# Token tiles loaded first, the split of the first weight tiles dealt out anew, and masked products turned by DMA as 16-bit halves

### Which function is being tuned?

```python
xn = _layernorm(x)                                   # x: 4 x 512 x 1024
# first net (A): half of the gates are set to zero, per token
s = silu(einsum('bsh,ih->bsi', xn, w_gate))          # I = 2752
_, idx = top_k(-abs(s), I // 2)                      # the I/2 smallest magnitudes
s = s.at[rows, idx].set(0.0) * einsum('bsh,ih->bsi', xn, w_up)
s = einsum('bsi,hi->bsh', s, w_down)
# second net (B)
g = silu((silu(xn @ W_gate.T) * (xn @ W_up.T)) @ W_down.T)
out = x + s * g                                      # float32 throughout
```

### What does the change do?

In the start, the DMA queue issues x of both token tiles ahead of weight tile 0 (before: weight tile 0 between the two). Weight tile 0 is rounded by ScalarE in two halves of 512 columns (before: by VectorE whole), its low part is all GpSimd's, and weight tile 1's low part goes to VectorE, which so has the odd tiles from 1 to 23 (before: from 3). All of xn is written by VectorE; the ScalarE path with `shift` is gone. TensorE turns x of token tile 1 before it takes up weight tile 1, takes the low parts of tile 0 later, and multiplies 8 filler identities in place of 9.

In the two down products, TensorE's 44 turns of `prods` are gone. For each of the six groups VectorE copies the low 16 bits and ScalarE the high 16 bits of the words into two compact runs in the space of the dead keys; SP's queue, between two weight loads, issues one 16-bit DMA transpose of up to 128x2048 into the space of hid_a_hi; VectorE and ScalarE interleave the halves again to float32; then the same rounding and subtraction as before, now from SBUF. The groups start at tiles AD0-6, -4, -1, +2, +5 and +8 (before: AD0-4, -3, +3, +6, +9, +12); the halves are joined three tiles later.

```diff
-IDLE = (3, 1, 5)
+IDLE = (6, 2)
...
-LO_DVE = tuple(range(3, 24, 2)) + (30, 39, 50, 59, 69, 80) + tuple(range(107, 131, 2))
+LO_DVE = tuple(range(1, 24, 2)) + (30, 39, 50, 59, 69, 80) + tuple(range(107, 131, 2))
...
-TURN_SLOT = [AD0 - LAST - 1, AD0 - LAST] + [AD0 + LAST + 3 * g for g in range(TURNS - 2)]
+TURN_SLOT = [AD0 - 6, AD0 - 4] + [AD0 - 1 + 3 * g for g in range(TURNS - 2)]
+TURN_LAG = 3
...
+        def half_of_prods(g, h):
+
+            c, n = slab_chunks(g), group_width(g)
+            got = prods[:, c, :, :].bitcast(U16).rearrange("p c t (f h) -> p t c f h", h=2)[:, :, :, :, h]
+            return words[g % 2][:, h * n:(h + 1) * n].rearrange("p (t c f) -> p t c f", t=NT, f=P), got
+
+        def half_of_raw(g, h):
+
+            c, n = slab_chunks(g), group_width(g)
+            begin = c.start * TB * 2 + h * n
+            put = hid_raw[g % 2][:, 0:c.stop - c.start, :].bitcast(U16).rearrange("p c (t f h) -> p t c f h", t=NT, h=2)[:, :, :, :, h]
+            return put, turned_words[:, begin:begin + n].rearrange("p (t c f) -> p t c f", t=NT, f=P)
...
             load_x(0)
+            load_x(1)
             for m in range(TILES):
                 q = slot(m)
-                if m == 1:
-                    load_x(1)
+                if m - RING in TURN_SLOT:
+                    g = TURN_SLOT.index(m - RING)
+                    begin, n = slab_chunks(g).start * TB * 2, 2 * group_width(g)
+                    sp.wait_ge(low_split, g + 1)
+                    sp.wait_ge(high_split, g + 1)
+                    sp.dma_start_transpose(turned_words[:, begin:begin + n].rearrange("p (b n) -> p b n", n=P),
+                                           words[g % 2][:, 0:n]).then_inc(turned[g % 2], 16)
...
                 turn_x(0)
                 idle(0)
-                high(0)
-                product(0, 0, 0, w_hi, first=True)
+                for j in range(KW):
+                    pe.wait_ge(hi_first, j + 1)
+                    product(0, 0, 0, w_hi, first=True, order=(j,))
+                product(0, 0, 1, w_hi)
                 idle(1)
-                pe.wait_ge(lo_first, 1)
-                product(0, 0, 0, w_lo, order=(1,))
-                weights(0)
-                product(0, 0, 0, w_lo, order=(0,))
-                product(0, 0, 1, w_hi)
-                idle(2)
+                turn_x(1)
                 high(1)
                 with_highs(0, 1)
-                turn_x(1)
                 with_highs(1, 0)
+                lows(0, 0)
+                with_highs(1, 1)
                 lows(0, 1).then_inc(tiles_done, 1)
-                with_highs(1, 1)
                 lows(1, 0)
...
+            def split_high_words(g):
+
+                act.wait_ge(masked, 2 * NT)
+                if g >= 2:
+                    act.wait_ge(turned[g % 2], 16 * (g // 2))
+                put, got = half_of_prods(g, 1)
+                act.activation(put, got, ACT.Copy).then_inc(high_split, 1)
+
+            def join_high_words(g):
+
+                act.wait_ge(turned[g % 2], 16 * (g // 2 + 1))
+                if g >= 2:
+                    act.wait_ge(hid_a_split, g - 1)
+                put, got = half_of_raw(g, 1)
+                act.activation(put, got, ACT.Copy).then_inc(high_joined, 1)
...
             x_high(0, 1)
+            hi_first_half(0)
             x_root(1)
+            hi_first_half(1)
             hi(1)
-            x_scaled()
             x_high(1, 0)
...
                 for g in range(TURNS):
-                    if m == TURN_SLOT[g] + 1:
+                    if m == TURN_SLOT[g]:
+                        split_high_words(g)
+                    if m == TURN_SLOT[g] + TURN_LAG:
+                        join_high_words(g)
                         hid_a_hi_group(g)
...
             norm_apply(0)
-            dve.wait_ge(landed[0], landed_count(0))
-            dve.tensor_copy(w_hi[0][:, :], w_raw[0][:, :]).then_inc(hi_first, 1)
-            dve.wait_ge(hi_first, 1)
-            dve.tensor_tensor(w_lo[0][:, BANK:H], w_raw[0][:, BANK:H], w_hi[0][:, BANK:H].bitcast(F32), ALU.subtract).then_inc(lo_first, 1)
-            x_low(0, 0)
             norm_stats(1, 0)
             ln(norm_stats(1, 1))
             norm_var(1)
+            x_low(0, 0)
             norm_apply(1)
...
                 for g in range(TURNS):
-                    if m == TURN_SLOT[g] + 2:
+                    if m == TURN_SLOT[g]:
+                        split_low_words(g)
+                    if m == TURN_SLOT[g] + TURN_LAG:
+                        join_low_words(g)
+                    if m == TURN_SLOT[g] + TURN_LAG + 1:
                         hid_a_lo_group(g)
```

More of the change, by code:

```diff
@@ L9 @@
 I16 = mybir.dt.int16
+U16 = mybir.dt.uint16
 U8 = mybir.dt.uint8
@@ L125, in part_end @@
     return B0 + 2 * part_chunks(part).stop if part < PARTS - 1 else BD0
-def turn_bank(g):
-    return 2 if g == 1 else 0
 def slot(m):
@@ L204, in build @@
         hid_a_lo = at("hid_a_lo", [NJ, TB], F32R, prods_at)
-        hid_a_hi = at("hid_a_hi", [NJ, TB], F32R, take(NJ * TB * 4))
+        hid_a_hi_at = take(NJ * TB * 4)
+        hid_a_hi = at("hid_a_hi", [NJ, TB], F32R, hid_a_hi_at)
+        turned_words = at("turned_words", [NJ * TB * 2], U16, hid_a_hi_at)
+        group_words = SLAB_TILES * TB * 2
+        words = [at(f"words{n}", [group_words], U16, key_at + 2 * n * group_words) for n in range(2)]
+        raw_at = key_at + 4 * group_words
+        hid_raw = [at(f"hid_raw{n}", [SLAB_TILES, TB], F32, raw_at + 2 * n * group_words) for n in range(2)]
         hid_b_at = take(NJ * TB * 4)
@@ L238, in build @@
         eps = small("eps", [NT])
-        shift = small("shift", [1])
         deviation = small("deviation", [NT])
@@ L265, in build @@
         hi_first = sem("hi_first")
-        lo_first = sem("lo_first")
         lo_pool = sem("lo_pool")
@@ L275, in build @@
         xn_normed = sem("xn_normed")
-        xn_scaled = sem("xn_scaled")
         xn_turned = sem("xn_turned")
@@ L302, in build @@
         masked = sem("masked")
-        turned = sem("turned")
+        low_split = sem("low_split")
+        high_split = sem("high_split")
+        turned = [sem(f"turned{n}") for n in range(2)]
+        low_joined = sem("low_joined")
+        high_joined = sem("high_joined")
         hid_a_split = sem("hid_a_split")
@@ L316, in rounded, with group_width @@
             if m == 0:
-                engine.wait_ge(hi_first, 1)
+                engine.wait_ge(hi_first, KW)
             else:
                 engine.wait_ge(hi_act, m)
+        def group_width(g):
+            c = slab_chunks(g)
+            return (c.stop - c.start) * P * NT
+        def half_of_prods(g, h):
[7 more added lines that the diff above has]
+            return put, turned_words[:, begin:begin + n].rearrange("p (t c f) -> p t c f", t=NT, f=P)
         block = ctx.enter_context(nc.Block())
@@ L375, in turn_x @@
                 for half in range(2):
[L376 to L379, removed]
+                    pe.wait_ge(xn_normed, 2 * t + half + 1)
                     for n in range(KC // 2):
@@ L483, in b_tile @@
                 ins.then_inc(tiles_done, 1)
[L485 to L496, removed]
             for part in range(PARTS):
@@ L537, in _ @@
             for c in range(NJ - LAST):
-                if BD0 + c in TURN_SLOT:
-                    turn(TURN_SLOT.index(BD0 + c))
                 weights(BD0 + c)
@@ L544, in _ @@
                 ins.then_inc(tiles_done, 1)
-            turn(TURN_SLOT.index(AD0 - LAST))
             for c in range(NJ - LAST, NJ):
@@ L565, in _ @@
                         pe.wait_ge(hid_a_split, c // SLAB_TILES + 1)
-                    if t == NT - 1 and c == 0:
-                        pe.wait_ge(hid_a_split, 2)
                     for piece in OUT_PIECES[2 * t:2 + 3 * t]:
@@ L572, in _ @@
             for c in range(LAST, NJ - LAST):
-                if AD0 + c in TURN_SLOT:
-                    turn(TURN_SLOT.index(AD0 + c))
                 weights(AD0 + c)
@@ L597, in hi, with hi_first_half @@
                 act.activation(w_hi[q][:, 0:w], w_raw[q][:, 0:w], ACT.Copy).then_inc(hi_act, 1)
+            def hi_first_half(j):
+                cols = slice(j * BANK, (j + 1) * BANK)
+                act.wait_ge(landed[0], landed_count(0))
+                act.activation(w_hi[0][:, cols], w_raw[0][:, cols], ACT.Copy).then_inc(hi_first, 1)
             def x_high(t, half):
@@ L607, in x_root @@
                 act.activation(deviation[:, t:t + 1], mean_var[:, t, 1:2], ACT.Sqrt, bias=eps[:, 0:1]).then_inc(xn_root, 1)
[L609 to L613, removed]
             def silu_a(g):
@@ L641, in hid_b_hi_part @@
                     act.activation(hid_b_hi[0:TAIL, c, :], hid_b_raw[0:TAIL, c, :], ACT.Copy).then_inc(hid_b_high, 1)
+            def split_high_words(g):
[10 more added lines that the diff above has]
+                act.activation(put, got, ACT.Copy).then_inc(high_joined, 1)
             def hid_a_hi_group(g):
```

(49 more changed lines are left out.)

### What did one profiled run look like?

How to read it: one execution, slowest core, us unless ns; L and a number is a source line. 1 busy time by engine, 2 the same in 40 slices (tenths; PEclk the granted TensorE clock), 3 DMA queues, 4 the chain that set the end, 5 groups by cost and what they waited for, 6 DMA issues and landing times.

```text
span 378.0 us, 5575 instructions; the slowest of 8 cores (375.4 to 378.0 us)
## 1 busy us (share of the span) xinstructions
PE 368.9 (98%) x2253; PEld 328.8 (87%) x2253; DVE 254.7 (67%) x385; ACT 250.3 (66%) x253; POOL 255.2 (68%) x111
## 2 busy tenths in 40 slices
PE   6999999999998999999999999999999999999996
PEld 6688888987886899999999999998888878888885
DVE  5789232079999999998789789682799462526203
ACT  3684344476996988997998998678953554544300
POOL 1686543795976959879868979876899525525404
PEclk9999999999999999999999999999999999999999
DMA  7975565775664655656565656666566627655303
GB/s 194 317 264 184 203 178 157 212 226 181 202 191 163 197 194 178 212 176 213 176 205 185 205 185 202 186 193 197 194 194 183 199 73 253 222 178 174 117 2 111
DMA packets 20762, 70.62 MB, mean 187 GB/s; under 512 B 2304, under 2 KB 3584, under 8 KB 20736
## 3 DMA queue, kind: packets, MB, share of 16 engines
q1 hardware_dynamic: 20736, 70.26, 58.8%
HBM read 69.21 MB, written 1.05 MB: 186 GB/s over the span
## 4 chain that ended last, share of the span: by engine, by line
PE 82%; DVE 11%; DMA 3%; ACT 2%; issue 1%; SPq 0%; DVEq 0%
PE ps L481 10%; PE ps L482 10%; PE ps L480 10%; PE ps L521 10%; PE ps L522 10%; PE ps L523 10%; PE ps L464 5%; PE ps L466 5%; PE ps L465 5%; DVE below L896 5%; PE ps L396 3%; DMA w_raw<-w_au 2%; DMA w_raw<-w_ag 2%; PE ps L495 1%; DVE w_lo L813 1%; DVE prods L839 1%
## 5 line engine op out<-in xcount | busy, mean ns | idle before, releaser
L743 POOL TENSOR_TENSOR w_lo<-w_raw,w_hi 128x1024 fp32r<-128x1024 f32 (+2 forms) x102 | 250.7, 2480 | 107.8 <-ACT w_hi L597 97.0
L597 ACT ACTIVATE w_hi<-w_raw 128x1024 fp32r<-128x1024 f32 (+1 forms) x130 | 133.3, 1048 | 54.4 <-DMA w_raw<-wd_a 23.8
L896 DVE TENSOR_SCALAR_CACHE_REDUCE below<-keys,cand 128x2752 uint8<-128x2752 f32 x31 | 95.2, 3071 | 0.0
L480 PE MATMUL ps<-xnT,w_hi 128*128 128x256 f32 x344 | 95.0, 276 | 0.0
L481 PE MATMUL ps<-xnT,w_hi 128*128 128x256 f32 x344 | 95.0, 276 | 0.0
L482 PE MATMUL ps<-xnT,w_lo 128*128 128x256 f32 x344 | 94.9, 276 | 0.0
L658 ACT ACTIVATE signs<-keys,cand 128x2752 bf16<-128x2752 f32 x31 | 80.1, 2585 | 8.8 <-DVE cand L907 8.6
L813 DVE TENSOR_TENSOR w_lo<-w_raw,w_hi 128x1024 fp32r<-128x1024 f32 (+1 forms) x29 | 53.8, 1862 | 22.7 <-ACT w_hi L597 22.7
L481 PEld LDWEIGHTS ps<-xnT,w_hi 128*128 128x128 f32 x344 | 64.6, 188 | 0.0
L480 PEld LDWEIGHTS ps<-xnT,w_hi 128*128 128x128 f32 x344 | 64.6, 188 | 0.0
L482 PEld LDWEIGHTS ps<-xnT,w_lo 128*128 128x128 f32 x344 | 64.6, 188 | 0.0
(11 more groups left out here) (114 smaller groups left out, 373.7 us busy)
## 6 DMA issues: line engine op xcount, KB each, us to landing
w_raw<-w_b SPq DMA_DIRECT2D x43, 512.0 KB, 3.4
w_raw<-wd_b SPq DMA_DIRECT2D x22, 512.0 KB, 4.7
w_raw<-wd_a SPq DMA_DIRECT2D x22, 512.0 KB, 4.0
w_raw<-w_ag SPq DMA_DIRECT2D x20, 512.0 KB, 5.7
w_raw<-w_au SPq DMA_DIRECT2D x20, 512.0 KB, 4.5
x_res<-x SPq DMA_DIRECT2D x4, 256.0 KB, 5.3
w_raw<-w_ag_rest SPq DMA_DIRECT2D x4, 192.0 KB, 2.7
w_raw<-w_au_rest SPq DMA_DIRECT2D x4, 192.0 KB, 3.9
```

The lines of the kernel that those rows point to most:

```text
L480: pe.matmul(dst, hi, xnT[:, 0, k, :], start=(k == 0), stop=False)
L597: act.activation(w_hi[q][:, 0:w], w_raw[q][:, 0:w], ACT.Copy).then_inc(hi_act, 1)
L743: pool.tensor_tensor(w_lo[q][:, 0:w], w_raw[q][:, 0:w], w_hi[q][:, 0:w].bitcast(F32), ALU.subtract).then_inc(lo_pool, 1)
L896: dve.tensor_scalar(below[:, :], keys[:, DVE_T, :], cand_f[:, DVE_T:DVE_T + 1], 0.0, ALU.is_lt, ALU.add, accum_out=counts[:, DVE_T:DVE_T + ...
```

### How long did it take before?

| | before |
|---|---|
| median of 3 runs | 380.23 us (379.09 to 380.38) |
| profiled execution | 379.76 us, span 378.0 us on the slowest core |
| spans of the eight cores | 375.4 to 378.0 us |
| granted TensorE clock | 0.997 to 1.0 on all cores |
| busy: TensorE, VectorE, ScalarE, GpSimd | 98%, 67%, 66%, 68% |
| moved by DMA | 70.62 MB, 187 GB/s over the span |

### Faster or slower?

The kernel now needs 0.77% more time.

The changed kernel took 382.64 us (median of 6 runs, 381.24 to 384.1) against 379.68 us (6 runs, 378.95 to 380.38): ratio 1.0077, 95% interval 1.0058 to 1.0096. It is slower by 3.0 us. The forecast was 374.6 us, with a range of 371.8 to 385; the time lies inside the range, but on the other side of no change.

The account below looks back on a forecast made before the run. TensorE was taken to bound the down products: 380.2 - 5.3 (turns) - 0.8 (start) = 374.1, plus half a microsecond for an occasional wait, gives 374.6 us, range 371.8 to 385.

Parts of the forecast that it names:

- TensorE's turns: In the down products TensorE is the bound, so dropping 44 turns takes 5.3 us off the end.
- The start: At the start TensorE takes up weight tile 1 about 1 us sooner; 0.8 us counted, passed on to the end.
- weight tile 0 would come some 1.5 us later: At the start weight tile 0 lands some 1.5 us later, as x of token tile 1 is loaded early.
- single late joins or loads do not reach TensorE: In the down products eight ring slots hold some 20 us of work, so single delays do not stop TensorE.
- The ring's 20 us of slack: In the down products the eight ring slots were said to hold some 20 us of work.
- ScalarE's added passes: Two more passes per full group in the down products, 2.1 us, against 4 us free in 8 us.
- an occasional wait: Half a microsecond added to the summed time of 374.1 us.
- the sum: 380.2 - 5.3 - 0.8 = 374.1, plus half a microsecond: 374.6 us.
- The other side: Transposes at four times a copy's time, 6.4 us per group, delay weight loads 16 us: about 388 us; slower had chance 0.25.

Follow-up runs that it names:

- The filler run: The changed kernel with 40 products of the identity put where TensorE waits for silu_g: 383.81 us, ratio 1.0116 to the kernel before.

### Why was the prediction wrong?

**The main cause of the measured outcome.** The changed kernel is 3.0 us slower because of one wait. ScalarE works in program order, and the change put the join, rounding and split of 16-bit words, and a weight tile that is loaded behind a transpose, ahead of silu_g, the pass that reads the second net's result out of PSUM and for which TensorE waits between the two down products. TensorE idled 4.0 to 6.5 us there and then ran 3 to 6 us at the lower clock. With silu_g moved ahead of this work, one group's join moved by one tile, and all else of the change kept, the kernel took 374.25 us (ratio 0.9859), 8.4 us less than the changed kernel. As means of the eight cores the wait was 5.4 us and the clock behind it cost 2.0 us. With 20 filler products in the wait the kernel took 380.14 us, and from the first product behind the wait to the end a core needed 64.1 us in place of 66.1. Together that is 7.4 us; with silu_g ahead the mean of the eight spans fell by 7.3 us (378.5 to 371.2, over all executions). The time is the slowest core's and fell by more, as the wait differed from core to core.

**TensorE's turns: right, as far as the runs show.** The forecast took 5.3 us off for the 44 turns. With silu_g moved ahead the kernel is 5.4 us faster than the kernel before; the start alone gives 0.6 of that. The other 4.8 us are what the turns gave when all that the transposes still cost is taken off; the two were not measured apart.

**The start: the size right, the reason not.** 0.8 us was forecast because TensorE would take up weight tile 1 about 1 us sooner. By means of the eight cores the tile's rounding did begin 0.6 us sooner (11.4 against 12.1), but TensorE took the tile up at 13.3 against 13.2. It turned x of token tile 1 first, then ran eight products in one piece where it had run four, and reached the second slab 1.1 us sooner (23.4 against 24.5). That this order is what gained is read from the traces; no run tried it apart. That weight tile 0 would come some 1.5 us later was right: its rounding began at 9.9 us against 8.3. With the start alone changed, the kernel took 379.0 us against 379.62, so 0.6 us, with an interval of 0.0 to 1.1.

**The step that failed: "single late joins or loads do not reach TensorE".** The ring's 20 us of slack is slack for weight tiles only. The forecast compared ScalarE's added passes with its idle time over 8 us, where they do fit (320 to 350: busy 18.1 of 30 us). It did not walk ScalarE's order at the border of the two nets. There silu_g has no slack of its own: its input is ready only when TensorE is nearly done with the second net, and TensorE has nothing else to do. In the changed kernel the four things ahead of silu_g took 5.2 us after the second transpose had landed, and that landing was at the very end of the second net. Of the 5.2 us ScalarE itself waited 1 us for VectorE's join. Half a microsecond had been set aside for "an occasional wait"; it was 5.4 us and 2.0 us of clock as means of the cores. Without this one wait the sum holds: 5.6 us had been forecast, and with silu_g ahead it was 5.4.

**The other side, as forecast, was another mechanism.** A slow transpose was to fill the DMA engines, at 6.4 us per group, and bring the weight loads 16 us behind, for 388 us. The 388 does not come out of its own terms: 374.6 + 16 is 390.6, and 16 us of lag would have fitted into the ring's 20 us. The price per group was lower than 6.4 us, though above a plain copy's. By the queue's busy share on all eight cores, the changed kernel used 251.1 us of the 16 engines in place of 223.9, which is 4.9 us for each full group (27.2 us over 5.5 groups); with silu_g ahead, the same six transposes came to 3.2 us. The loads held: TensorE was busy for every microsecond from 320 to 350, with the DMA share at 0.86. Plain copies of the same bytes in their place still took 380.76 us and left a mean wait of 3.3 us, so the transposes' own speed explains less than half of the wait. In the kernel with silu_g ahead the six transposes are all still there, and no core waits at this place.

The Trainium skill, "Advanced Engine Details and Errata", section X-Bar Transpose (TRN2), says that transposing DMAs are as fast as regular ones. This case does not bear it out: 3.2 to 4.9 us of engine time for a full group here, against 1.9 us for the plain copies of the same bytes (234.5 us less the same 223.9, over 5.5). The Trainium skill, "VectorE: DVE Perf Modes", section The three transpose paths, gives 1309 ns for one 128x128 block of 16-bit values (bf16) by DMA. A group has 16 such blocks, which one after the other would be an estimated 20.9 us. The trace of the changed kernel (core 4) has 4.4 to 9.3 us from issue to landing of a whole group, so by that figure blocks in one transfer overlap.

### What carries over to other kernels?

When work is added to an in-order engine that has idle time, walk that engine's program order up to each result for which the bounding engine waits without an alternative; room on average is no answer. Anything that hangs on a slow transfer, including weight tiles loaded behind it in the same queue, belongs behind such a result. And price an idle stretch of TensorE with the slow clock after it: here 2.0 us on top of 5.4.

### What did the runs show of the hardware?

- A 16-bit transpose of 128x2048 held the issuing queue for 1.3 to 7.3 us on core 4 of the changed kernel, where the issue of a plain copy of the same size took 0.5 us. So the next weight load was issued late: at 304.59, after a transpose issued at 297.27.
- The copies of 16-bit halves did not cost alike: ScalarE 1.04 us to split and 1.37 us to join; VectorE 0.68 us to split, but 0.76 to 2.37 us to join a full group in the same kernel. VectorE's joins went with GpSimd's subtractions. On each core of the changed kernel the one join that met none took 0.76 to 0.78 us, and the four that did took 1.5 to 2.4 us: some 0.6 us plus all the time that GpSimd was busy meanwhile (2.32 us with 1.72 us of it for the join at 306.57 on core 4). No run kept the two apart, so this is read from the rows only. At the border ScalarE waited 1 us for that join.
- 20 identity products of 128x128 float32, recorded as 40 matmuls, took 4.6 us of TensorE, and 40 took 8.85 us, 0.22 us each; the turns in the kernel before, of the same shape, had cost 0.12 us each (eight of them 0.97 us). The filler run was mis-sized by taking one for the other.
- The clock fell behind long waits, but the length of the wait alone does not tell when. After 6.07 us (core 4 of the changed kernel) the first product was slow already; after 4.02 us (core 2) the first four stepped at 0.23 to 0.33 us and the slow ones began at 311.53, 1.4 us behind the wait. With plain copies in place of the transposes, products were slow behind 2.2 us of waiting (core 5, from about the fifth product), while with the second join behind silu_g none were slow behind 3.0 us (core 2). On the eight cores of the changed kernel the slow stretch lasted 3.1 to 6.1 us.
